# Rotary attention: the end of a query tile without spare products, its last group turned into another PSUM bank, and the group maximum taken in the waits

**Trace summary.** How to read it: one execution, slowest core, us unless ns; L and a number is a source line. 1 busy time by engine, 2 the same in 40 slices (tenths; PEclk the granted TensorE clock), 3 DMA queues, 4 the chain that set the end, 5 groups by cost and what they waited for, 6 DMA issues and landing times. The chain is left out here.

```text
span 3165.1 us, 46321 instructions
## 1 busy us (share of the span) xinstructions
PE 2708.5 (86%) x15756; PEld 1681.9 (53%) x15756; DVE 1705.3 (54%) x3591; ACT 1498.1 (47%) x3363; POOL 965.2 (30%) x928
## 2 busy tenths in 40 slices
PE   5989888987989888888989888879999888859993
PEld 2557444454557444444566444545565444439993
DVE  4653456754654456655644456646644466535555
ACT  4625256643634355625533465426442565426661
POOL 1026311212026311212045222220154222137772
PEclk9989999998989999999989999999989999979997
DMA  2003000001013000000012000010021000047773
GB/s 83 2 21 118 30 1 1 1 1 35 2 44 123 1 1 1 1 21 15 21 45 102 0 1 1 1 35 1 21 77 70 1 1 1 1 105 227 220 220 124
DMA packets 87315, 140.36 MB, mean 44 GB/s; under 512 B 30538, under 2 KB 49684, under 8 KB 86048
## 3 DMA queue, kind: packets, MB, share of 16 engines
q1 hardware_dynamic: 81392, 125.34, 12.8%
q0 software_dynamic: 5696, 12.11, 1.3%
HBM read 124.95 MB, written 12.61 MB: 43 GB/s over the span
## 5 line engine op out<-in xcount | busy, mean ns | idle before, releaser
L1873 POOL TENSOR_TENSOR work<-work,KF 128x512 f32<-128x512 f32 x160 | 203.2, 1270 | 692.2 <-PE ps L1930 691.3
L1188 PE MATMUL ps<-parts 128*128 128x512 f32 x1440 | 353.6, 407 | 26.4 <-DVE work L1363 16.4
L253 PE MATMUL ps<-ident_bf 128*128 128x512 bf16 x1092 | 283.1, 402 | 93.0 <-DVE work L2194 27.0
L1188 PEld LDWEIGHTS ps<-parts 128*128 128x128 f32 x1440 | 282.1, 198 | 100.8 <-issue 38.0
L1195 POOL TENSOR_TENSOR parts<-work,parts 128x256 fp32r<-128x256 f32 (+1 forms) x252 | 284.7, 1145 | 64.3 <-ACT parts L1643 42.0
L2181 DVE TENSOR_TENSOR work<-ps,TB 128x512 f32<-128x512 f32 x320 | 205.9, 685 | 121.1 <-PE ps L1943 120.2
L2108 ACT ACTIVATE work<-work 128x512 f32<-128x512 f32 x320 | 195.4, 631 | 128.4 <-DVE work L2181 128.2
L253 PEld LDWEIGHTS ps<-ident_bf 128*128 128x128 bf16 x1092 | 101.1, 102 | 259.4 <-DVE work L2194 34.9
L1943 PE MATMUL ps<-work,W1S 64*128 64x512 f32 x640 | 180.6, 640 | 15.9 <-DVE work L2181 15.7
L1951 PE MATMUL ps<-work,W2B 128*64 128x512 f32 x640 | 172.6, 616 | 17.7 <-ACT work L2093 17.6
L1195 DVE TENSOR_TENSOR parts<-work,parts 128x512 fp32r<-128x512 f32 x172 | 143.1, 832 | 55.6 <-ACT parts L1307 55.0
(11 more groups left out here) (306 smaller groups left out, 5405.7 us busy)
## 6 DMA issues: line engine op xcount, KB each, us to landing
work<-in_w_e_dram SPq DMA_DIRECT2D x184, 256.0 KB, 3.2
work<-in_w_e_dram SPq DMA_DIRECT2D x40, 768.0 KB, 4.4
work<-in_w_qkv_dram SPq DMA_DIRECT2D x4, 3072.0 KB
work<-gates_dram SPq DMA_DIRECT2D x32, 256.0 KB, 3.5
tokens_dram<-X SPq DMA_DIRECT2D x8, 512.0 KB, 3.8
work<-results_dram SPq DMA_DIRECT2D x8, 512.0 KB, 5.5
work<-in_x_dram SPq DMA_DIRECT2D x5, 512.0 KB, 6.8
R<-in_ctx_dram SPq DMA_DIRECT2D x4, 512.0 KB, 4.0
```

The lines of the kernel that those rows point to most:

```text
L253: pe.matmul(core.ps[bank][:, :], core.ident_bf[:, :], free(core.ident_bf[:, :], (0, TT), (1, P)), start=True, stop=True)
L1188: last = pe.matmul(out, self.W[a][slot][:, at(k):at(k) + P], rhs(b, k), start=start and n == 1, stop=stop and n == 3 * len(ks))
L1873: pool.tensor_tensor(SC[:, 8 * g:8 * g + 8], SC[:, 8 * g:8 * g + 8], core.KF[:, v // 4:v // 4 + 8], ALU.add).then_inc(kf, 1)
```

**Timings so far.**

- time, median of 3 runs: 3161.45 us (3160.41 to 3162.12)
- time of the profiled execution: 3167.01 us
- its span: 3165.1 us
- mean granted clock of PE: 0.947 of full speed
- PE busy: 2708.5 us, 86%
- DVE busy: 1705.3 us, 54%
- ACT busy: 1498.1 us, 47%
- POOL busy: 965.2 us, 30%

**Computes.**

```python
def _forward(x, w_qkv, w_o, log_p, log_a, w1, b1, w2, b2):
    qkv = jnp.dot(x, w_qkv).reshape(Bx, Lx, 3, H, D)
    ...
    q = _apply_rope(q, cos, sin)
    k = _apply_rope(k, cos, sin)
    scores = jnp.einsum('bhid,bhjd->bhij', q, k) * scale
    kerple = -p * jnp.log1p(a * dist[None])
    attn_t = jnp.transpose(scores, (0, 2, 3, 1))
    kerple_t = jnp.broadcast_to(jnp.transpose(kerple, (1, 2, 0))[None], attn_t.shape)
    combined = jnp.concatenate([attn_t, kerple_t], axis=-1)
    hdn = jax.nn.gelu(jnp.dot(combined, w1) + b1, approximate=False)
    refined = jnp.dot(hdn, w2) + b2
    refined = jnp.transpose(refined, (0, 3, 1, 2))
    scores = scores + kerple[None] + refined
    scores = jnp.where(causal[None, None], scores, -jnp.inf)
    weights = jax.nn.softmax(scores, axis=-1)
    out = jnp.einsum('bhij,bhjd->bhid', weights, v)
    out = jnp.transpose(out, (0, 2, 1, 3)).reshape(Bx, Lx, H * D)
    return jnp.dot(out, w_o)
```

**Patch.** PE's ten spare products at the end of a tile, with the waits for the last sum (`fa`) and for the maximum (`mx`) between them, are taken out; the first tile of a sequence keeps six, written into bank 6, with the wait for the last sum between them. The last group of a tile is turned into bank 2 instead of bank 0, and waits for the copy out of bank 2 (`tev`) instead of for the sum of the group before (`fa`). DVE takes `running_max` of the third and second group from the end around the sum of the last but one, reduces this maximum ahead of the last sum, then reduces the last group's scores by themselves and joins the two by a minimum of the negated values. The third head's probabilities, which are turned into bank 2, wait for the last sum. One group less per tile goes through `running_max`, and the counts of its semaphore follow.

```diff
--- before.py
+++ after.py
@@ -1832,6 +1832,7 @@
     OT = PR[:, 0:2, :].rearrange("p a b -> p (a b)").rearrange("p (c t) -> p c t", c=8)
     RF = a.take(2, S)
     NM, DEN, RD = a.take(64), a.take(64), a.take(64)
+    NM2 = a.take(2, H1)
 
     turn = turn_x(core, "d")
     s = lambda x: core.sem("d_" + x)
@@ -1849,6 +1850,7 @@
     norm = Norm(core, "d")
     base = [2 * it * (it + 1) for it in range(TT + 1)]
     last_group = lambda it: 4 * (it + 1) - 1
+    refined_bank = lambda it, g: 2 if g == last_group(it) else 0
 
     def table(it, g, hf):
 
@@ -1955,10 +1957,12 @@
             def turn_refined(it, g):
                 n = base[it] + g
                 pe.wait_ge(rfc, n + 1)
-                if n >= 1:
+                if g == last_group(it):
+                    pe.wait_ge(tev, n + 1)
+                elif n >= 1:
                     pe.wait_ge(fa, n)
                 for j in range(4):
-                    last = pe.transpose(ps[0][:, j * P:(j + 1) * P], RF[:, n % 2, (3 - j) * P:(4 - j) * P], core.ident[:, :])
+                    last = pe.transpose(ps[refined_bank(it, g)][:, j * P:(j + 1) * P], RF[:, n % 2, (3 - j) * P:(4 - j) * P], core.ident[:, :])
                 last.then_inc(rft, 1)
 
             def turn_probs(it, h):
@@ -1967,7 +1971,7 @@
                 if h >= 4:
                     pe.wait_ge(pt, n - 3)
                 elif h == 2:
-                    pe.wait_ge(tev, base[it + 1])
+                    pe.wait_ge(fa, base[it + 1])
                 elif h == 3:
                     pe.wait_ge(fa, base[it + 1])
                 for j in range(it + 1):
@@ -2024,11 +2028,10 @@
                 refine(it, last_group(it))
                 turn_refined(it, last_group(it) - 1)
                 turn_refined(it, last_group(it))
-                spare(core, pe, 2, 3)
-                pe.wait_ge(fa, base[it + 1])
-                spare(core, pe, 2, 5)
-                pe.wait_ge(mx, it + 1)
-                spare(core, pe, 2, 2)
+                if it == 0:
+                    spare(core, pe, 6, 3)
+                    pe.wait_ge(fa, base[it + 1])
+                    spare(core, pe, 6, 3)
                 if it >= 1:
                     pe.wait_ge(hs, 2 * base[it + 1] - 1)
                     out(it - 1)
@@ -2156,7 +2159,7 @@
                 dve.wait_ge(rft, n + 1)
                 dve.wait_ge(kf, n + 1)
                 c = SC[:, 8 * g:8 * g + 8]
-                dve.tensor_tensor(c, ps[0][:, :].rearrange("p (b h j) -> p b h j", h=H1, j=4), c, ALU.add).then_inc(fa, 1)
+                dve.tensor_tensor(c, ps[refined_bank(it, g)][:, :].rearrange("p (b h j) -> p b h j", h=H1, j=4), c, ALU.add).then_inc(fa, 1)
 
             def running_max(it, g):
                 n = base[it] + g
@@ -2165,7 +2168,7 @@
                 dve.wait_ge(fa, n + 1)
                 so_far = GM if g >= 2 else SC[:, 0:8]
                 if g >= 2:
-                    dve.wait_ge(gm, n - it - 1)
+                    dve.wait_ge(gm, n - 2 * it - 1)
                 dve.tensor_tensor(GM, so_far, SC[:, 8 * g:8 * g + 8], ALU.max).then_inc(gm, 1)
 
             copy_scores(0)
@@ -2185,14 +2188,16 @@
                         add_refined(it, g - 2)
                     if g >= 3:
                         running_max(it, g - 3)
+                running_max(it, last_group(it) - 2)
                 add_refined(it, last_group(it) - 1)
+                running_max(it, last_group(it) - 1)
+                dve.wait_ge(gm, base[it + 1] - 2 * (it + 1))
+                dve.tensor_reduce(NM2[:, 0, :], GM.rearrange("p b h j -> p h b j"), AX.XY, ALU.max, negate=True)
                 add_refined(it, last_group(it))
-                running_max(it, last_group(it) - 2)
-                running_max(it, last_group(it) - 1)
-                running_max(it, last_group(it))
-                dve.wait_ge(gm, base[it + 1] - it - 1)
-                dve.tensor_reduce(NM[:, H1 * it:H1 * (it + 1)], GM.rearrange("p b h j -> p h b j"), AX.XY, ALU.max,
-                                  negate=True).then_inc(mx, 1)
+                dve.wait_ge(fa, base[it + 1])
+                own(dve, dve.tensor_reduce(NM2[:, 1, :], SC[:, 8 * last_group(it):8 * last_group(it) + 8].rearrange("p b h j -> p h b j"),
+                                           AX.XY, ALU.max, negate=True))
+                dve.tensor_tensor(NM[:, H1 * it:H1 * (it + 1)], NM2[:, 0, :], NM2[:, 1, :], ALU.min).then_inc(mx, 1)
                 if it == 0:
                     dve.wait_ge(cg, 1)
                     dve.tensor_scalar(core.context_gates[:, :], ps[7][0:GATES, :], core.gate_bias[1][:, :], None,
```

**Estimate beforehand.** At a query tile's end nothing runs beside the chain, so its length sets the time. Savings of 55 us in twelve ends and 7.5 us in four make 63 us, about 3098 us; predicted 3097 us, range 3078 to 3113 us.

**After the run.** The edit saved 2.4% of the run time.

| | before | after |
|---|---|---|
| time, median of 4 runs | 3160.93 us (3153.65 to 3162.12) | 3083.27 us (3081.69 to 3088.7) |
| ratio, 95% interval | | 0.9762 (0.9744 to 0.9779) |
| profiled execution, span | 3165.1 us | 3080.6 us |
| mean granted clock | 0.947 | 0.953 |

The change made the kernel 77.7 us faster (3160.93 - 3083.27). The two profiled executions differ by 84.5 us.

The account below looks back on a forecast made before the run.

Parts of the forecast that it names:

- PE's branch takes 4.6 us less an end: Twelve ends with `it` of 1 or more: ACT's table load at about 541.7 instead of 546.39, 55 us in all.
- PE's branch still ends last: Same twelve ends: PE's output product ends near 541.6, after DVE's maximum at some 541.0.
- the last turn no longer waits for the sum before it: PE's last turn follows ACT's copy ending at 537.04, starting near 537.3 and ending near 537.9.
- 1.9 us in the four first ends: Ends with `it` of 0: gates' product starts at 420.3 instead of 422.18, four times, 7.5 us.
- the clock is an open term of up to 2 us an end behind the output product, little of it counted: The 7 us dip to 0.76 of full speed may shrink as PE's waits go from two to one.
- The way to slower: Without spares, low clock costs 3.6 us in the output product and 3.6 us after, twelve times; slower by over 0.2%: 3%.

**Why the prediction was right.**

3097 us was predicted, in a range of 3078 to 3113 us; 3083.27 us was measured. The direction and the mechanism were right; two terms were sized too small.

**Main cause.** In twelve of sixteen tile ends the first exponential needs two things: the row maximum from DVE, and the output product of the tile before from PE. The kernel before ran them one behind the other, as PE waited for the maximum before it started the product. The change runs them side by side. From ACT's last copy to its table load it takes 4.27 us instead of 9.35 us, 61 us in twelve ends, of 77.7 us measured. About 9 us of the 61 come from the other PSUM bank of the last group (with bank 0 put back the table load came 0.75 us later in each end). The other 52 us, by difference, come from taking the wait and the spare products out ahead of the output product, and none from DVE's new order: with DVE's old order put back, the table load still came 4.27 us after the copy.

With only PE's wait for the maximum put back in the changed kernel it took 3163.2 us, none of the gain left. Two costs make up these 80 us. With that wait and ten spare products in its shadow it took 3118.1 us, so 35 us are the wait's place in the queue and 45 us are the clock, which falls when nothing covers the wait. The 45 us are not part of the gain, as the kernel before had its spare products. There the wait's place cost more than 35 us: the product started 5.63 us after the copy (3.74 us with the wait put back), since the maximum was done 5.13 us after the copy instead of 3.68 us and two spare products stood behind it. What the kernel before gains from losing the wait alone was not run, and neither were the four first ends by themselves.

**Step: PE's branch takes 4.6 us less an end.** It was 5.08 us. I let the output product start 0.9 us after the copy, adding a whole turn of 0.63 us behind a start-up of 0.3 us. It starts 0.54 us after it: the last turn's weights begin to load 0.04 us after the copy (519.51), the product's at 519.90 right behind them, and the product starts before the turn's row has ended at 520.17. That is 0.3 us of the 0.48 us; the rest is rounding, as the forecast's own table load at 541.7 instead of 546.39 makes 4.7 us and not 4.6. Twelve times 0.48 us is 5.8 us of the miss.

**Step: PE's branch still ends last.** Right: the product ends 4.16 us after the copy, the maximum is done 3.68 us after it (forecast 4.6 and 4.0 us). The margin is wider than the 0.5 us between them: with DVE's part put back as it was, the maximum came 4.38 us after the copy, behind the product, and was still hidden by ACT's table load of 1.28 us. Once PE no longer waits for it, the earlier maximum buys nothing in these ends, and two of the four first ends were 0.2 us shorter with DVE's old order (in the other two a dip of the clock hid it). It matters while PE waits: with wait and spares in the changed kernel the table load came 7.56 us after the copy, against 9.35 us before, and 1.45 of these 1.79 us are the earlier maximum.

**Step: the last turn no longer waits for the sum before it.** Right. With the last group turned into bank 0 again, the table load came 0.75 us later in each of the twelve ends, 9.1 us.

**Step: 1.9 us in the four first ends.** In the first tile of a sequence no output product is due, and the next stage's gates are computed there. It was 2.17 us, as the gates' products start 3.47 us after the copy instead of 5.63 us. The forecast was 3.75 us: the last sum came 2.76 us after the copy instead of some 2.85 us, and the three spare products behind it delayed the gates by 0.66 us and not by three times 0.28 us.

**Step: the clock is an open term of up to 2 us an end behind the output product, little of it counted.** The dip behind the third tile's end is as deep as before (0.76 over 7 us). Yet the clock gave 3.4 us in two output products that had run slow before, 1.7 us in one first end and 1.5 us between the table loads. With the 5.8 us and 1.1 us above (4 x 0.27) this is 13.5 us, about the distance from 3097 to 3083 us. The profiled pair has 8.3 us more, mostly a stretch of low clock in layer 0 of the kernel before, ahead of all changed code, which the change cannot have caused. That clock gains and mis-sized terms add up to the distance is in part luck: the forecast looked for a clock gain behind the output product, where the dip did not shrink, and these dips differ from trace to trace.

**The way to slower** (without spares the clock falls before the output product, 3185 us) did not come about: all twelve output products took 3.62 us after the change. It is a real mechanism, though, and its condition was stated wrongly. Not the lack of spare products but idle time of PE lets the clock fall, and the change removed both at once. With the wait back and no spares, ten of twelve products took 5.4 to 6.7 us; with the wait and ten spares all twelve took 3.72 us.

The Trainium skill, page "TensorE: Matmul & The Clock Gate", section "HAM oscillation — how this bites in real kernels", describes a loop whose matmuls restart at half clock after each wait for data, and for such a loop it advises to restructure it so that PE stays busy. The runs here agree: putting the product into the wait (3083 us) beat both filling the wait with spares (3118 us) and leaving it empty (3163 us).

**What to carry to other kernels.**

Spare products that keep the clock up were worth their time here only in the shadow of a wait; first look for useful work behind the wait which does not need what is waited for, and move it ahead. When such spares are taken out, take out the wait that they covered too, or the clock can take more than the spares cost (here 45 us against 28 us). When two branches meet, time both from a common event, and count what the consumer does by itself before it needs each (here a table load of 1.28 us) as slack.

**What the runs showed of the hardware.**

- The granted clock fell after an idle time of PE of 3.03 us: with the wait alone, stretches before and over the output product read 1.00 and 0.68, and ten of twelve products took 5.41 to 6.71 us instead of 3.62 us. In two ends the same idle time had no such effect (3.72 us). After 0.87 us of idle time all twelve took 3.72 us.
- In the kernel before, spares had left PE idle for at most 1.69 us in one piece, and still two of twelve output products ran partly slow (4.94 us, granted clock 0.73 over one of them).
- The same program in the same place can run at another clock: layer 0 of the first sequence read 0.75 over 25 us in one trace and 1.00 in the other, worth 8.4 us. Single executions of the kernel before ran from 3149.75 to 3167.01 us, so differences of under 10 us between medians of a few runs are weak evidence by themselves. The distance from ACT's last copy to its table load is better: it repeats within 0.02 us in those of a trace's twelve ends whose output products ran at full clock. The stretches from a table load to the next do not repeat so well, as the clock's dips fall in them (21.1 and 25.1 us for the same stretch of one trace).
